# Autocorrelation block: real transforms of 65 cosines and 63 sines in place of Hartley-type pairs

### What does this kernel compute?

```python
Q = _linear(query, Wq, bq).reshape(Bx, Lx, H, DK).transpose(0, 2, 1, 3)
K = _linear(key, Wk, bk).reshape(Bx, Lx, H, DK).transpose(0, 2, 1, 3)
V = _linear(value, Wv, bv).reshape(Bx, Lx, H, DK).transpose(0, 2, 1, 3)
Qf = jnp.fft.rfft(Q, axis=2)
Kf = jnp.fft.rfft(K, axis=2)
corr = jnp.fft.irfft(Qf * jnp.conj(Kf), n=Lx, axis=2)
corr_mean = corr.mean(axis=-1)
...
top_w, top_idx = jax.lax.top_k(corr_mean, top_k)
top_w = jax.nn.softmax(top_w, axis=-1)
...
for i in range(top_k):
    gidx = (pos[None, None, :] - top_idx[:, :, i, None]) % Lx
    rolled = jnp.take_along_axis(V, gidx[..., None], axis=2)
    out = out + top_w[:, :, i, None, None] * rolled
out = out.transpose(0, 2, 1, 3).reshape(Bx, Lx, D)
out = _linear(out, Wo, bo)
```

### What does the change do?

One transform of 128 columns, 65 cosines and 63 sines, is used for the query input and for the context. Key, value and query are projected from it once; a second query projection, in two halves of 64 columns of the transform, has cosines and sines exchanged. GpSimd multiplies query with key, VectorE the exchanged query with key, and one reduction sums both products over the channels of a head. The two parts are joined in the inverse transform, as two accumulating matmuls. The same is done with the value in the last part, where VectorE no longer adds the parts. The value's bias is added by GpSimd in one partition, ScalarE copies the value out of PSUM, key and query have two banks each, the order on TensorE is new, and the last copies take two sequences at once. Not shown: names of semaphores, sizes of tiles, the load of the larger table of constants.

```diff
@@ -1007,11 +1005,11 @@
     def by_chunk(ap):
         return ap.rearrange("p (c t) -> p c t", c=C4)
 
-    dft, inv_dft, wq, wk, wv, wo, iota, cx = au.dft, au.inv, au.wq, au.wk, au.wv, au.wo, au.iota, au.ctx
+    dft, wq, wk, wv, wo, iota, cx = au.dft, au.wq, au.wk, au.wv, au.wo, au.iota, au.ctx
     bias, out_bias, ctx_loaded = au.bias, au.out_bias, au.ctx_loaded
-    bank_zq, bank_zc = core.bank[0], core.bank[6]
-    bank_qc, bank_qs, bank_ke, bank_ko = core.bank[2:6]
-    bank_vc, bank_vs = core.bank[1], core.bank[7]
+    bank_zz, bank_c = (core.bank[0], core.bank[6]), (core.bank[0], core.bank[6])
+    bank_kk, bank_qq = (core.bank[3], core.bank[7]), (core.bank[2], core.bank[1])
+    bank_x, bank_vv = core.bank[4], core.bank[5]
 
     def four(ap):
         return ap.rearrange("p (i d) -> p i d", i=Q)
...
@@ -1033,13 +1031,11 @@
     y = sb("li_y", [T, H4, K4])
     yT = sb("li_yT", [128, C4, T])
     n_au = sb("au_n", [T, 2, Q, D])
-    zq = sb("au_zq", [D, 2, 2, T])
-    zc = sb("au_zc", [D, 2, 2, T])
-    q_cas, q_sac = sb("au_q_cas", [T, Q, D]), sb("au_q_sac", [T, Q, D])
-    k_even = sb("au_k_even", [T, Q, D])
-    even, odd = sb("au_even", [T, 2, Q, D]), sb("au_odd", [T, 2, Q, D])
-    v_cos, v_sin = sb("au_v_cos", [T, B, D]), sb("au_v_sin", [T, B, D])
-    spec = sb("au_spec", [T, B, NH5])
+    z = sb("au_z", [D, 2, 2 * T])
+    q_sp, k_sp5 = sb("au_q_sp", [T, 2, Q, D]), sb("au_k_sp5", [T, 2, Q, D])
+    prod = sb("au_prod", [T, 2, 2, Q, D])
+    v_sp = sb("au_v_sp", [T, B, D])
+    spec = sb("au_spec", [T, 2, B, NH5])
     corr = sb("au_corr", [128, HALVES, T])
     top_v = sb("au_top_v", [128, HALVES, 8])
     top_i = sb("au_top_i", [128, HALVES, 8], U32)
@@ -1048,21 +1044,21 @@
     pick = sb("au_pick", [128, HALVES, TOP, T])
     kern_t = sb("au_kern_t", [T, BH])
     k_sp = sb("au_k_sp", [T, 2, B, NH5])
-    y_sin = sb("au_y_sin", [T, B, D])
-
-    def by_head(eng, y_cos, v, r, g, done):
+    y_odd = sb("au_y_odd", [T, B, D])
+
+    def by_head(eng, dst, r, g, done):
 
         seqs = slice(Q * g, Q * g + Q)
         k = k_sp[:, r, seqs, :].rearrange("p b h -> p (b h)").unsqueeze(2).to_broadcast([T, Q * NH5, D5])
-        eng.tensor_tensor(y_cos[:, seqs, :].rearrange("p i (h d) -> p (i h) d", d=D5),
-                          v[:, seqs, :].rearrange("p i (h d) -> p (i h) d", d=D5), k, ALU.mult)\
+        eng.tensor_tensor(dst[:, seqs, :].rearrange("p i (h d) -> p (i h) d", d=D5),
+                          v_sp[:, seqs, :].rearrange("p i (h d) -> p (i h) d", d=D5), k, ALU.mult)\
             .then_inc(done, 1)
 
     def sync(sp):
         au.load(sp, a)
         ro.load(sp, a)
         for g in range(2, groups):
-            sp.wait_ge(c_turned, Q * (g - 1))
+            sp.wait_ge(transformed, Q * (g - 1))
             au.load_ctx(sp, a, g)
 
     def dve_first(dve):
...
@@ -1153,22 +1149,22 @@
 
         def correlate(g, par):
             dve.wait_ge(projected, Q * (g + 1))
-            for dst, bank, b in ((q_cas[:, :, :], bank_qc, bias[0]), (k_even[:, :, :], bank_ke, bias[1]),
-                                 (q_sac[:, :, :], bank_qs, bias[0])):
-                dve.tensor_tensor(dst, four(bank[:, :]), b[:, :, :], ALU.add).then_inc(spectra, 1)
-            dve.wait_ge(spectra, 5 * g + 3)
-            dve.tensor_tensor(odd[:, par, :, :], four(bank_ko[:, :]), q_sac[:, :, :], ALU.mult)\
-                .then_inc(odd_done, 1)
-            dve.tensor_tensor(v_cos[:, Q * g:Q * g + Q, :], four(bank_vc[:, :]), bias[2][:, :, :], ALU.add)\
-                .then_inc(spectra, 1)
-
-            dve.tensor_copy(v_sin[:, Q * g:Q * g + Q, :], four(bank_vs[:, :])).then_inc(spectra, 1)
+            if g >= 2:
+                dve.wait_ge(paired, g - 1)
+            dve.tensor_tensor(k_sp5[:, par, :, :], four(bank_kk[par][:, :]), bias[1][:, :, :], ALU.add)\
+                .then_inc(k_biased, 1)
+            dve.wait_ge(k_biased, g + 1)
+            dve.tensor_tensor(prod[:, par, 1, :, :], four(bank_x[:, :]), k_sp5[:, par, :, :], ALU.mult)\
+                .then_inc(crossed, 1)
+            dve.tensor_tensor(q_sp[:, par, :, :], four(bank_qq[par][:, :]), bias[0][:, :, :], ALU.add)\
+                .then_inc(q_biased, 1)
 
         def head_sums(g, par):
 
-            dve.wait_ge(diff_done, g + 1)
-            dve.tensor_reduce(spec[:, bass.ds(Q * g, Q), :],
-                              even[:, par, :, :].rearrange("p i (h d) -> p i h d", d=D5), AX.X, ALU.add)\
+            dve.wait_ge(crossed, g + 1)
+            dve.wait_ge(paired, g + 1)
+            dve.tensor_reduce(spec[:, :, Q * g:Q * g + Q, :].rearrange("p k i h -> p k (i h)"),
+                              prod[:, par, :, :, :].rearrange("p k i (h d) -> p k (i h) d", d=D5), AX.X, ALU.add)\
                 .then_inc(summed, 1)
 
         dve.wait_ge(au_early_rstd, 2)
...
@@ -1221,13 +1217,6 @@
                               ALU.add).then_inc(kernels, 1)
             count += 1
 
-        def convolve(g):
-            seqs = slice(Q * g, Q * g + Q)
-            dve.wait_ge(y_cos_done, g + 1)
-            dve.wait_ge(y_sin_done, g + 1)
-            dve.tensor_tensor(y_cos[:, seqs, :], y_cos[:, seqs, :], y_sin[:, seqs, :], ALU.add)\
-                .then_inc(conv_done, 1)
-
         def au_finish(g):
             dve.wait_ge(wo_done, Q * (g + 1))
             dve.tensor_tensor(core.x[:, Q * g:Q * g + Q, :], four(core.bank[2 + g % 2][:, :]),
...
@@ -1236,13 +1225,11 @@
             for b in range(Q * g, Q * g + Q):
                 dve.bn_stats(core.stats[:, b, :], core.x[:, b, :]).then_inc(au_stat, 1)
 
-        dve.wait_ge(k_spec_copied, 2)
+        dve.wait_ge(k_spec_copied, 1)
+        dve.wait_ge(v_biased, groups)
+        for g in range(groups):
+            by_head(dve, y_even, 0, g, y_even_done)
         dve.wait_ge(biased, B)
-        by_head(dve, y_cos, v_cos, 0, 0, y_cos_done)
-        for g in range(1, groups):
-            by_head(dve, y_cos, v_cos, 0, g, y_cos_done)
-            convolve(g - 1)
-        convolve(groups - 1)
         for g in range(groups):
             au_finish(g)
             dve.wait_ge(au_stat, Q * (g + 1))
...
@@ -1257,22 +1244,23 @@
         inverse_deviation(core, pool, LATE, au_var, au_rstd)
         for g in range(groups):
             par = g % 2
-            pool.wait_ge(spectra, 5 * g + 2)
+            pool.wait_ge(q_biased, g + 1)
             if g >= 2:
                 pool.wait_ge(summed, g - 1)
-            pool.tensor_tensor(even[:, par, :, :], q_cas[:, :, :], k_even[:, :, :], ALU.mult)\
-                .then_inc(even_done, 1)
-            pool.wait_ge(odd_done, g + 1)
-            pool.wait_ge(even_done, g + 1)
-            pool.tensor_tensor(even[:, par, :, :], even[:, par, :, :], odd[:, par, :, :], ALU.subtract)\
-                .then_inc(diff_done, 1)
+            pool.tensor_tensor(prod[:, par, 0, :, :], q_sp[:, par, :, :], k_sp5[:, par, :, :], ALU.mult)\
+                .then_inc(paired, 1)
+            pool.wait_ge(v_copied5, g + 1)
+            pool.tensor_tensor(v_sp[0:1, Q * g:Q * g + Q, :], v_sp[0:1, Q * g:Q * g + Q, :], bias[2][0:1, :, :],
+                               ALU.add).then_inc(v_biased, 1)
         pool.wait_ge(au_normed, B)
         with pool.Fori(0, B) as b:
             pool.tensor_tensor(core.x[:, b, :], core.x[:, b, :], out_bias[:, :], ALU.add).then_inc(biased, 1)
         pool.wait_ge(k_spec_copied, 2)
+        pool.wait_ge(v_biased, groups)
         for g in range(groups):
-            by_head(pool, y_sin, v_sin, 1, g, y_sin_done)
-        pool.wait_ge(conv_done, groups)
+            by_head(pool, y_odd, 1, g, y_odd_done)
+        pool.wait_ge(y_odd_done, groups)
+        pool.wait_ge(y_even_done, groups)
         then.pool_first(pool)
         for g in range(groups):
             inverse_deviation(core, pool, four_seqs(g), ro_var, ro_rstd, g)
...
@@ -1323,24 +1311,24 @@
         values(B - 1)
         gates(B - 1)
 
-        def copy_transforms(b, par, reused=True):
-            act.wait_ge(q_turned, b + 1)
-            if reused:
+        def copy_transforms(b):
+            act.wait_ge(transformed, b + 1)
+            if b >= 2:
                 act.wait_ge(projected, b - 1)
-            act.activation(zq[:, par, :, :], bank_zq[:, 0:2 * T].rearrange("p (k t) -> p k t", k=2),
-                           ACT.Copy).then_inc(zq_copied, 1)
-            act.wait_ge(c_turned, b + 1)
-            act.activation(zc[:, par, :, :], bank_zc[:, 0:2 * T].rearrange("p (k t) -> p k t", k=2),
-                           ACT.Copy).then_inc(zc_copied, 1)
-
-        for par in range(2):
-            copy_transforms(par, par, reused=False)
-        with act.Fori(1, B // 2) as i:
-            for par in range(2):
-                copy_transforms(2 * i + par, par)
+            act.activation(z[:, b % 2, :], bank_zz[b % 2][:, 0:2 * T], ACT.Copy).then_inc(z_copied, 1)
+
+        def copy_values(g):
+            act.wait_ge(projected, Q * (g + 1))
```

(225 more changed lines are left out.)

### What does the profiler show before the change?

One profiled execution on the slowest core, in us unless ns is written; L12 is line 12 of the kernel. 1 busy time (PEld: TensorE's weight loads), 2 busy tenths in 40 slices (PEclk: granted clock), 3 DMA queues, 4 the chain that ended last, 5 costly groups with the idle time before them and its releaser, 6 DMA issues.

```text
span 552.7 us, 13890 instructions
## 1 busy us (share of the span) xinstructions
PE 477.6 (86%) x5520; PEld 387.4 (70%) x5520; DVE 346.7 (63%) x974; ACT 246.3 (45%) x530; POOL 211.2 (38%) x246
## 2 busy tenths in 40 slices
PE   2799999999999998999999999999578573899960
PEld 1577777777777677889989988888467462776630
DVE  5566777777787554666666675533787788754113
ACT  3766676666655436555555543222032100255520
POOL 3555857879924422300000010211653100657730
PEclk9899999999999999999999999999698687699985
DMA  7972052200000300300000000000015200144407
GB/s 214 368 323 87 17 178 72 84 4 2 2 4 1 87 1 2 91 0 0 0 0 0 0 0 1 20 20 1 1 39 189 83 1 1 36 112 126 125 28 228
DMA packets 26795, 35.28 MB, mean 64 GB/s; under 512 B 5292, under 2 KB 18808, under 8 KB 26488
## 3 DMA queue, kind: packets, MB, share of 16 engines
q1 hardware_dynamic: 23720, 30.28, 17.0%
q0 software_dynamic: 1280, 2.71, 1.8%
q10 hardware_dynamic: 1744, 1.58, 0.8%
HBM read 28.97 MB, written 5.58 MB: 63 GB/s over the span
## 4 chain that ended last, share of the span: by engine, by line
PE 71%; DVE 19%; issue 3%; ACT 3%; DMA 2%; POOL 1%; SPq 0%; DVEq 0%; POOLq 0%; ACTq 0%
PE bank L1368 8%; PE bank L723 6%; PE bank L1422 5%; PE bank L703 5%; PE bank L1938 4%; DVE at_nmax L552 4%; PE bank L697 4%; PE bank L684 4%; PE bank L1492 3%; PE bank L1410 3%; PE bank L1436 3%; PE bank L1930 3%; PE bank L778 3%; PE bank L1399 2%; PE bank L766 2%
## 5 line engine op out<-in xcount | busy, mean ns | idle before, releaser
L552 DVE TENSOR_REDUCE at_nmax<-bank 128x4 bf16<-128x512 f32 x128 | 82.4, 686 | 42.8 <-PE bank L684 42.8
L473 ACT ACTIVATE at_p<-bank 128x512 f32<-128x512 f32 x128 | 69.2, 596 | 39.1 <-PE bank L703 39.1
L104 POOL TENSOR_TENSOR var<-var,eps 128x4 f32<-128x4 f32 (+1 forms) x10 | 2.2, 224 | 144.4 <-DVE var L97 144.4
L697 PE MATMUL bank<-ident_b,at_nmax 128*128 128x128 bf16 x512 | 43.1, 223 | 4.4 <-DVE at_nmax L552 3.4
L697 PEld LDWEIGHTS bank<-ident_b,at_nmax 128*128 128x128 bf16 x512 | 31.0, 98 | 19.1 <-issue 10.3
L1769 POOL DMA_INDIRECT mo_rows<-mo_table,mo_src_row x20 | 23.2, 1158 | 43.1 <-DVE mo_dst_row L2103 38.2
L723 PE MATMUL bank<-at_p,at_v 128*32 128x128 f32 x1024 | 35.0, 276 | 0.8 <-DVE x L569 0.5
L154 PE MATMUL bank<-ident_b 128*128 128x128 bf16 x324 | 31.0, 266 | 3.6 <-DVE au_pick L1215 1.8
L1938 PE MATMUL bank<-mo_w,mo_h 128*128 128x128 f32 (+1 forms) x192 | 32.7, 291 | 0.3
L1938 PEld LDWEIGHTS bank<-mo_w,mo_h 128*128 128x128 f32 (+1 forms) x192 | 22.9, 169 | 11.9 <-issue 6.9
L1422 PE MATMUL bank<-li_v,li_am 128*128 128x65 f32 x256 | 30.4, 272 | 0.4 <-issue 0.4
(11 more groups left out here) (283 smaller groups left out, 1222.1 us busy)
## 6 DMA issues: line engine op xcount, KB each, us to landing
fo_w<-in_up_stages SPq DMA_DIRECT2D x9, 512.0 KB, 9.2
fo_w<-in_down_stages SPq DMA_DIRECT2D x9, 512.0 KB, 4.6
at_k_ctx<-in_ctx_heads SPq DMA_DIRECT2D x1, 4096.0 KB, 22.7
mo_w<-in_L_ffn_W SPq DMA_DIRECT2D x16, 256.0 KB, 3.2
mo_planes<-mo_zeros SPq DMA_DIRECT2D x1, 2048.0 KB, 7.6
mo_table<-mo_n SPq DMA_DIRECT2D x1, 1088.0 KB, 4.0
x<-in_x SPq DMA_DIRECT2D x4, 256.0 KB, 3.6
au_ctx<-in_ctx SPq DMA_DIRECT2D x4, 256.0 KB, 3.3
```

Source lines behind the costliest of these rows:

```text
L473: act.activation(m.p[:, s % 2, J * g:J * g + J, :], bank_t[g][:, :].rearrange("p (j t) -> p j t", j=J), ACT.Exp, scale=scale).then_inc(exp ...
L552: dve.tensor_reduce(m.nmax[:, J * g:J * g + J], bank_s[g % 2][:, :].rearrange("p (j t) -> p j t", j=J), AX.X, ALU.max, negate=True).then_i ...
L697: pe.matmul(bank_t[g][:, j * T:(j + 1) * T], m.nmax[:, h:h + 1].to_broadcast([T, T]), core.ident_b[:, :], start=(j == 0), stop=False, skip ...
```

### How long did it take before?

| | before |
|---|---|
| time, median of 3 runs | 555.24 us (552.1 to 555.88) |
| span of the profiled execution | 552.7 us |
| PE busy | 477.6 us (86%) |
| DVE busy | 346.7 us (63%) |
| ACT busy | 246.3 us (45%) |
| POOL busy | 211.2 us (38%) |

### What was expected?

TensorE was taken to set the pace where the four groups are projected. Gains of 14.5 - 0.8 + 1 + 1, about 16 us, gave 539.5 us, range 535 to 546 us.

### Faster or slower?

The edit saved 2.9% of the run time.

The changed kernel took 536.62 us (median of 4 runs, 536.43 to 537.83), the kernel before 555.35 us on the same chip (4 runs, 552.1 to 555.88). The ratio is 0.9705 with a 95% interval of 0.9674 to 0.9737: 18.7 us or 3.0% less. The spans of the two profiled executions, 552.7 and 534.9 us, differ by 17.8 us.

What follows compares the result with a forecast made beforehand.

Steps and rivals of the forecast that it cites:

- A sequence costs TensorE 1.35 to 1.57 us instead of 2.20: Four groups' projections: two half-width transforms and five projections' worth of matmuls take 1.35 to 1.57 us a sequence, from 2.20.
- the upper case: Exchanged query in the groups: its two halves each cost a full projection, counting as two; 1.57 us a sequence.
- The stall of 2.2 us a group shrinks to some 0.7 us: Groups, where TensorE follows VectorE through single banks: two banks for key and query cut 2.2 us to some 0.7.
- Each of three groups gains 4 us: Four groups' projections: a group takes about 7 us instead of 10.99, 4 us less, three times.
- The first group gains 2.5 us: First group: about 2.5 us less, as its gain partly fills gaps of the linear attention.
- Behind the last group 0.8 us are lost: Behind the last group: GpSimd's product starts after the query's bias and two products are reduced, adding 0.8 us.
- Filler matmuls drop out of the inverse transform, 1 us: Inverse transform: one round of filler matmuls drops out, about 1 us less.
- The last part gains 1 us: Last part: VectorE loses four additions, TensorE gets two inverse matmuls a sequence for one; 1 us counted of 4.5.
- The way to the other side: the projections at the clock of 0.57 seen in the choice of lags: Groups: less dense projections at 0.57 clock take 12 to 13 us each, kernel about 562 us; slower by over 1%: 0.02.

### Why was the prediction right?

The main cause of the gain is less work and less waiting on TensorE while the four groups are projected: from the first to the fourth group's first bias addition the kernel took 33.8 us before and 21.9 us after, 11.9 of the 17.8 us between the two traces. Of the 3.5 us that a middle group gained (10.99 to 7.46 us), 2.1 us are work, 2.20 to 1.68 us for each of four sequences, and 1.4 us are waiting. TensorE is the limit there: with each half-width transform issued twice (0.45 us a sequence) a middle group grew by 1.79 us, all that was put in. And the second pair of banks is needed in the new order of the work on TensorE: with one bank each for key and query the three groups took 35.8 us, more than in the kernel before. What the second pair would give in the old order was not measured.

The forecast was 539.5 us with 535 to 546 us; 536.6 us were measured. Step by step:

- *A sequence costs TensorE 1.35 to 1.57 us instead of 2.20.* This missed: it costs 1.68 us. The operations of 128 columns take 0.22 us each, as was reckoned, but the two halves of 64 columns take 0.57 us with the gap ahead of them, more than the upper case (two full ones, 0.45 us). With the exchanged query as one projection of 128 columns (its cosines and sines then not exchanged) value and query took 0.45 us instead of 0.79, and the kernel 532.5 us. The Trainium skill, TensorEngine Tiling (Array Packing), Key Properties, states that changing the tiling mode drains TensorE; the 0.20 us ahead of the halves, gone when they are, agree with that.
- *The stall of 2.2 us a group shrinks to some 0.7 us.* Right: 7.46 us of a middle group less four times 1.68 us leaves 0.7 us, a wait for ScalarE's copy.
- *Each of three groups gains 4 us.* They gained 11.9 us in sum, but not for that reason alone. Against a second execution of the kernel before, traced later, whose groups ran at a granted clock of 1.00, the gain is 32.13 - 21.88 = 10.3 us, 3.4 us a group: 3.5 us in the middle one, which the forecast took for all, and 3.1 us in the third (10.14 to 7.03 us). The other 1.66 us were a fall of the clock in the first trace of before (0.87 over its first group). The term was oversized by 1.7 us, and that it came out near 12 us was luck. Against that second execution the whole span shrank by 14.5 us. But at 551.2 us it is one of the shortest runs of the kernel before, whose medians were 553.75 to 555.57 us.
- *The first group gains 2.5 us.* Right: 2.3 us.
- *Behind the last group 0.8 us are lost.* Right: 4.71 against 3.95 us.
- *Filler matmuls drop out of the inverse transform, 1 us.* Near: 1.35 us. About 0.8 us is that (2.09 us from the first inverse matmul to ScalarE's copy before, 1.26 after), and 0.4 us comes from VectorE starting on the first of the two copied kernel spectra.
- *The last part gains 1 us.* This is the term that was mis-sized: 3.3 us. The forecast had the four additions of VectorE go (4.5 us) and counted most of it as eaten by TensorE's second inverse matmul. But VectorE was the limit: it was busy for all of the 8.34 us from its first product to its first addition to x, and 5.68 us are left. The additions put back brought 8.34 us back. TensorE's doubled inverse made VectorE wait for only 0.55 and 0.20 us. What kept the gain there at 2.66 us was mostly something else: VectorE's four products took 5.14 us instead of 4.17, as more of them ran beside GpSimd's. The middle stretch lost 0.3 us. The other 0.9 us were a clock of 0.84 against 1.00 in the routing logits; in the second trace of before it was 1.00 there too (26.83 against 27.75 us for the whole part), so this share may be chance.
- *The way to the other side: the projections at the clock of 0.57 seen in the choice of lags.* It did not come, the groups ran at 1.00, and the choice of the lags itself at 0.60. But the danger was real: with one bank each for key and query the clock fell to half in each group. Fillers in the same wait kept it at 1.00, and the kernel took 543.7 us instead of 551.4 (0.981 and 0.994 of the kernel before on the same chip).

The terms as measured add up: 0.6 us that the changed kernel was ahead before the block, 2.3 + 11.9 - 0.8 + 1.35 + 3.3, less 0.9 us that all behind the block took longer, which is 17.8 us. The change touches nothing in that last stretch: with the same code there it took 121.5 to 124.1 us in the six other traces of these experiments, so its 0.9 us are no effect of the change.

### What carries over to other kernels?

A wait on TensorE can have two prices: its own length, and the slower clock of the work behind it. Here waits of 2.2 us in each group cost 6.8 us by their length and 7.1 us by the clock. Where such a wait recurs, give it a second bank, or fill it with useless matmuls until there is one. Count a gain from a second trace of the kernel before, or from its quiet groups, since a fall of the clock in the only trace enters the sum as if it were work. Splitting a projection into two halves of 64 columns for the sake of its layout costs more than a whole projection, here 0.57 against 0.22 us. And when an engine is busy through a whole stretch, it is the one to take work from, whatever is added to another that has room; but what is left on it may run slower, and of 4.2 us of additions the stretch gave back 2.66 us.

### What was not expected of the hardware?

The step to matmuls of 64 columns of weights and back: 0.42 us for the projection ahead instead of 0.22, then 0.37 us for the pair.

VectorE's four normalisations of a group took 3.03 us while GpSimd worked, against 1.18 us in the kernel before, where GpSimd was done 0.3 us after they began; the longest single one took 1305 ns, the median 340. This is VectorE's timeline in the first group of the kernel after:

```profile
351.85 0.68 DVE L1159 TENSOR_TENSOR au_q_sp<-bank,au_bias_q 128x512 f32<-128x512 f32 x1
352.45 3.03 DVE L112 TENSOR_SCALAR au_n<-x,mean,rstd 128x128 f32<-128x128 f32 x4
355.39 1.21 DVE L1166 TENSOR_REDUCE au_spec<-au_prod 128x128 f32<-128x1024 f32 x1
```

And GpSimd's:

```profile
352.61 1.30 POOL L1250 TENSOR_TENSOR au_prod<-au_q_sp,au_k_sp 128x512 f32<-128x512 f32 x1 [4.48 <-DVE au_q_sp L1159]
353.87 1.26 POOL L1253 TENSOR_TENSOR au_v_sp<-au_v_sp,au_bias_v 1x512 f32<-1x512 f32 x1
```

The last of the four normalisations starts at 355.1 us, when GpSimd ends. The Trainium skill, SBUF — State Buffer, section "SBUF: two separate sides", states that VectorE in a two-port mode and GpSimd lock each other out of a shared port pair for whole instructions; the trace agrees with it, but no row says whether the normalisations run in that mode, and no run here took GpSimd's work away to test it. VectorE's products of the last part were slower beside GpSimd too, in the kernel before: 1.56 us for the one at 406.68 us, while GpSimd multiplied, and 0.68 us for the one at 409.64 us, when it had ended. In the groups it costs nothing, as TensorE sets the pace, but with the exchanged query as one projection VectorE was within 0.3 us of doing so. In the last part VectorE sets the pace, and there it does cost time. GpSimd's value bias on one partition (1x512) takes 1.26 us, as long as its product on 128 partitions.

The clock also fell in a place that no edit touches. In two traces, the one with one bank each for key and query and the one with the additions put back, TensorE stopped at 40.0 us for 1.88 and 2.15 us, between two matmuls of one row with no wait between them in the program, and no releaser is named. The granted clock read 0.50 from 44 to 46 us, 0.88 from 42 to 56 us, and the first bias addition came 3.8 and 4.1 us later. In the six other traces TensorE stops near there for at most 0.54 us, and the clock is 1.00 from 42 to 56 us. So here too the fall came behind a stop of TensorE. Times of single kernels that differ by 4 us or less are therefore better compared by the stretch than by the whole.
